# Decoder's first layer: a third PSUM bank in the ring of the row maxima, and GpSimd's constant fills in pieces

**Trace summary.** The page is one execution under the profiler, slowest core; times in us unless marked ns, Lnnn a source line. Parts: engine busy times, 40 slices in busy tenths (PEclk is TensorE's granted clock), DMA queues, the critical chain, the costliest instruction groups (busy, mean ns, idle before and its releaser), DMA issues. The chain is left out here.

```text
span 1137.2 us, 20219 instructions
## 1 busy us (share of the span) xinstructions
PE 909.1 (80%) x6211; PEld 506.2 (45%) x6277; DVE 677.7 (60%) x1860; ACT 563.1 (50%) x983; POOL 279.2 (25%) x372
## 2 busy tenths in 40 slices
PE   5567899855678999999999984385699999999861
PEld 2443344333452332232323232245377677767751
DVE  8677787235665775776776325553456666665532
ACT  2656566733575554555555654140133565455431
POOL 9859985031000000000000010001102233323333
PEclk9868999976888999999999997587799999999885
DMA  3776653134657555555555310001000000000000
GB/s 111 172 143 183 193 168 109 49 114 172 227 176 195 144 159 136 152 158 154 142 162 147 82 33 20 28 1 47 0 1 1 4 1 3 4 3 1 3 3 5
DMA packets 90988, 102.46 MB, mean 90 GB/s; under 512 B 35736, under 2 KB 60252, under 8 KB 90396
## 3 DMA queue, kind: packets, MB, share of 16 engines
q1 hardware_dynamic: 90104, 101.26, 31.5%
q10 hardware_dynamic: 804, 0.20, 0.1%
HBM read 90.27 MB, written 10.96 MB: 89 GB/s over the span
## 5 line engine op out<-in xcount | busy, mean ns | idle before, releaser
L1121 DVE CUSTOM_DVE_ANT_0 bank<-bank,x_bias,x_top 128x640 f32<-128x640 f32 x256 | 212.4, 890 | 67.0 <-PE bank L1268 66.5
L1082 ACT ACTIVATE x_work<-bank 128x512 f32<-128x512 f32 x320 | 182.6, 600 | 123.4 <-PE bank L1372 106.6
L724 POOL TENSOR_SCALAR r_zero<-r_raw 128x1024 bf16<-128x1024 int32 (+1 forms) x56 | 139.6, 2512 | 22.3 <-DMA r_raw<-in_mask_Bx1xSxS_ik 17.2
L1370 PE MATMUL bank<-x_q_aug,x_keys_x 96*128 96x512 bf16 x320 | 123.9, 387 | 9.1 <-DMA x_q_aug<-x_top_rows 8.8
L1372 PE MATMUL bank<-x_bias_T,ident_b 128*128 128x512 bf16 x292 | 112.7, 386 | 0.0
L2198 PE MATMUL bank<-Z,d_probs_T 128*128 128x128 f32 x816 | 110.2, 278 | 2.1 <-DVE d_probs_T L2175 1.1
L1266 PE MATMUL bank<-x_keys_m,x_q_aug 96*128 x256 | 103.3, 405 | 9.3 <-DVE x_top L1121 4.4
L409 ACT ACTIVATE a_work<-bank 128x512 f32<-128x512 f32 (+3 forms) x192 | 85.2, 495 | 51.1 <-PE bank L651 42.3
L1483 POOL MEMSET f_w_in<- 128x768 f32 x1 | 0.7, 739 | 417.5 <-POOLq L74 417.5
L2294 PE MATMUL bank<-ZT,d_y_T 128*128 128x512 f32 (+1 forms) x208 | 101.7, 602 | 0.7 <-ACT d_y_T L1975 0.7
L2198 PEld LDWEIGHTS bank<-Z,d_probs_T 128*128 128x128 f32 x816 | 100.3, 193 | 4.1 <-DVE d_probs_T L2175 2.3
(11 more groups left out here) (381 smaller groups left out, 1527.1 us busy)
## 6 DMA issues: line engine op xcount, KB each, us to landing
r_raw<-in_mask_Bx1xSxS_ik SPq DMA_DIRECT2D x48, 512.0 KB, 3.7
x_bias_T<-scr_bias SPq DMA_DIRECT2D x80, 256.0 KB, 2.6
x_bias<-scr_mask SPq DMA_DIRECT2D x56, 320.0 KB, 3.2
x_raw<-in_mask_Bx1xSxS_ik SPq DMA_DIRECT2D x3, 2560.0 KB, 12.0
x_keys_x<-scr_k SPq DMA_DIRECT2D x80, 48.0 KB, 1.9
scr_k<-x_k_kept SPq DMA_DIRECT2D x14, 240.0 KB, 2.3
x_keys_m<-scr_k SPq DMA_DIRECT2D x14, 240.0 KB, 2.7
Z<-in_ctx SPq DMA_DIRECT2D x5, 640.0 KB
```

Of the source, the lines that this page charges most:

```text
L724: nc.gpsimd.tensor_scalar(self.zero[:, slot, 0:b - a], self.raw[:, n % 3, 0:b - a], 0.0, None, ALU.is_equal).then_inc(self.marked, 1)
L1082: nc.scalar.activation(probs[:, n % 8, :], bank[:, 1 + n % 3, :], ACT.Exp).then_inc(exp_done, 1)
L1121: nc.vector.tensor_tensor_reduce(out=m_bank(n), in0=m_bank(n), in1=bias[:, qt, :], scale=1.0, scalar=top[:, at:at + 1], op0=ALU.add, op1=A ...
L1370: nc.tensor.matmul(out, keys_x[:AUG, kt, j, :], q_aug[:AUG, GH * g + j, b * 512:(b + 1) * 512], start=True, stop=False)
```

**Old kernel.**

| | us |
|---|---|
| median of 3 runs | 1134.6 (1134.06 to 1136.2) |
| the profiled execution, its own time | 1138.88 |
| its span | 1137.2 |
| TensorE busy (matmuls) | 909.1 (80%) |
| VectorE busy | 677.7 (60%) |
| ScalarE busy | 563.1 (50%) |
| GpSimd busy | 279.2 (25%) |
| granted clock of TensorE, mean | 0.9 of 2.4 GHz |

**Task.**

```python
def _L0_attn_ref(inputs, W_qkv, b_qkv, W_out, b_out):
    x = inputs @ W_qkv + b_qkv
    x = x.reshape(Bv, HEADS, Sv, -1)
    q, k, v = jnp.split(x, 3, axis=-1)
    scale = (2 * HIDDEN) ** (-0.5)
    qk = jnp.einsum('bhse,bhte->bhst', q, k) * scale
    mask = jnp.triu(jnp.full((Sv, Sv), -jnp.inf, dtype=qk.dtype), k=1)
    attn = jax.nn.softmax(qk + mask, axis=-1)
    sa = jnp.einsum('bhst,bhte->bhse', attn, v).reshape(Bv, Sv, -1)
    return sa @ W_out + b_out
...
x = x + _L0_attn_ref(_layernorm(x, axis=-1), L0_attn_W_qkv, ...)
x = x + _L0_xattn_ref(_layernorm(x, axis=-1), ctx_1024, ctx_1024, mask_Bx1xSxS2_ik0, ...)
... # four more blocks
```

**Patch.** The ring of the maxima has three banks (4, 5, 6) for all tiles that are issued before the step in which the exponentials begin, and the two banks 5 and 6 from there on; the wait of TensorE is for the last tile that had the same bank. GpSimd fills the constant rows of the queries and of the keys by 8 memsets each in place of one, and those of the values by 4 in place of one.

```diff
--- before.py
+++ after.py
@@ -234,8 +234,16 @@
 
             return bank[:, (4, 7, 5, 6)[t % 4], 0:3 * D]
 
+
+        def ring_bank(m):
+            return 4 + m % 3 if m < slot["m", LAG] else 5 + m % 2
+
         def ring(m):
-            return bank[:, 5 + m % 2, :]
+            return bank[:, ring_bank(m), :]
+
+        def taken(m):
+
+            return max((n + 1 for n in range(max(0, m - 3), m) if ring_bank(n) == ring_bank(m)), default=0)
 
         PICK, TURN, OUT = 8, 14, 20
         STEPS = LAG + NM + OUT + 1
@@ -316,11 +324,19 @@
             nc.gpsimd.iota(nk_i[:].rearrange("p (r i) -> p r i", i=W), pattern=[[1, R], [16, W]], base=0,
                            channel_multiplier=0).then_inc(nk_made, 1)
             pool.wait_ge(nk_made, 1)
-            nc.gpsimd.memset(queries, 0.0).then_inc(q_zeros, 1)
+
+            piece = S // 2 * 2
+            for i in range(H // 2):
+                ins = nc.gpsimd.memset(queries[:, piece * i:piece * (i + 1)], 0.0)
+            ins.then_inc(q_zeros, 1)
             pool.wait_ge(q_zeros, 1)
-            nc.gpsimd.memset(keys, minus_ones).then_inc(k_ones, 1)
+            for i in range(H // 2):
+                ins = nc.gpsimd.memset(keys[:, piece * i:piece * (i + 1)], minus_ones)
+            ins.then_inc(k_ones, 1)
             pool.wait_ge(k_ones, 1)
-            nc.gpsimd.memset(v_aug[:], 0.0).then_inc(zeroed, 1)
+            for i in range(0, H, 4):
+                ins = nc.gpsimd.memset(v_aug[:, i:i + 4], 0.0)
+            ins.then_inc(zeroed, 1)
             pool.wait_ge(zeroed, 1)
             nc.gpsimd.memset(v_aug[:, :, :, E:E + 1], 1.0).then_inc(v_ones, 1)
             scan.mark(pool)
@@ -600,8 +616,8 @@
                         pe.wait_ge(k_in, min(h + 1, 4))
                         if h >= 4:
                             pe.wait_ge(k_in_act, h - 3)
-                    if m >= 2:
-                        pe.wait_ge(m_done, m - 1)
+                    if taken(m):
+                        pe.wait_ge(m_done, taken(m))
                     nc.tensor.matmul(ring(m)[:, 0:w], q_aug[:, h, qt * P:(qt + 1) * P],
                                      k_aug[:, h, first:first + w], start=True, stop=True).then_inc(m_ps, 1)
                 i = batch_at(s)
```

**After the run.** The edit hardly moved the run time (-0.33%).

| | before | after |
|---|---|---|
| median of 20 runs, us | 1134.22 (1130.53 to 1138.27) | 1129.79 (1125.11 to 1135.25) |
| ratio after / before, 95% interval | | 0.9967 (0.9953 to 0.9980) |
| span of the profiled execution, us | 1137.2 | 1128.2 |

The kernel became 4.4 us faster in the median. The two profiled executions differ by 9 us, but about half of that is spread between executions, since the profiled one of before took 1138.88 us, 4.7 us more than its kernel's median. Where the second block has its first weights, the trace after is 4.7 us ahead (241.82 us against 246.52).

The account below looks back on a forecast made before the run. Up to 97 us it saw no engine at its limit, only a VectorE-TensorE hand-over, then nearly full TensorE. Fills 6 plus bank 3 made 9 us, capped at 5.2, less 1: 1134.6 - 4.2 = 1130.4 us, range 1126.5 to 1134.0.

Parts of the forecast that it names:

- The 4.8 us that the forecast then took off: First block: of 9 us, a cap at mask tile 15 left 5.2, and marks later by about 1 us left 4.2.
- Long fills block VectorE, pieces let it in: First block's fills: VectorE's 6.61 us mask waits on GpSimd's fill; with 0.87 us pieces, biases start 4.9 us earlier.
- the 12.6 of the forecast: First block: predicted start of VectorE's biases, near 12.6 us, 4.9 us earlier than before.
- The fills are worth 6 us at the start of the maxima: Start of the maxima: biases 4.9 us earlier, the 2.90 us cast losing another 1.4; taken as 6 us.
- The third bank is worth 3 us: Maxima of the first block: the bank removes VectorE's short idle times while TensorE turns operands; 3 us taken.
- 3 of 7.0 us: VectorE's waits at the masked maximum: 3 of 7.0 us go; waits behind splits, up to 3.0 us each, stay.
- The marks of the mask cap the gain at 5.2 us, and slip by 1 us: Mask tile 15: marked by 82.28, counted at 87.50 us, capping the gain at 5.2; delayed fills slip marks about 1 us.
- The forecast's step from 9 us down to 5.2: Before the exponentials: fills and bank make 9 us, but tile 15's mark lets only 5.2 us arrive.
- TensorE carries the rest to the end: From the exponentials on: the full TensorE carries the remaining 4.2 us to the kernel's end.
- 6 + 3, cut to 4.2: First block: 6 us from fills plus 3 from the bank, cut by the 5.2 us cap and 1 us slip.

Follow-up runs that it names:

- the two traces of before: The kernel before, unchanged, was traced a second time beside its first profiled execution; the second trace measured 1132.97 us.

**Why the forecast time was met, and which of its terms were not.**

The forecast was 1130.4 us, 4.2 us less than before; the median became 1129.79 in place of 1134.22 us, ratio 0.9967 (0.9953 to 0.9980). **The main cause of the gain is the third bank of the ring.** Alone, with the fills in one memset each, it took 1129.51 us, ratio 0.9959 (0.9941 to 0.9977), as much as both parts together. The fills in pieces alone took 1133.91 us, ratio 1.0003 (0.9982 to 1.0025): no gain that the runs can see. (The traces alone would not have told the two apart: the last outputs of the first block came at 231.06 us with the bank alone and at 231.51 with the pieces alone, while the medians differ by 4.4 us. Where the rest of that difference lies was not found.)

That the sum came out is partly luck. The fills were put at 6 us and brought 2.2. The 4.8 us that the forecast then took off, for a limit and for later marks, were not lost there: 5.7 us had arrived when the first group's maxima were turned, and 1.6 us of it went later, at a wait that the forecast did not have. In what follows a count is TensorE's product that counts the marks of one mask tile, and it waits for GpSimd's mark of that tile; the turned maxima are the product that turns the first group's maxima for their DMA.

- *Long fills block VectorE, pieces let it in.* Right in its mechanism. VectorE's mask of 128x128 took 6.61 us with one memset, 3.19 with two pieces and 0.60 with eight; with one and with two pieces it ended within 0.1 us of the memset that it had met. The biases began at 13.38 us in place of 17.47, 0.8 us later than the 12.6 of the forecast, since VectorE waited for the projections until then. An addition with one operand in PSUM was not held (1.07 us for two, in the middle of a fill), and one with both in SBUF took 0.68 us during the fills, but 1.56 us before, when it met the start of GpSimd's marking, which reads SBUF. The Trainium skill, page "SBUF — State Buffer", section "Who interferes with whom", says that the pair of ports that VectorE and GpSimd share is an exclusive lock for the whole instruction, taken by copies, casts and tensor_scalar in their two-port modes, and by a second SBUF operand only against a GpSimd instruction that reads. For the memsets this case's traces agree: what met one ended with it. For the marking they differ: the addition of 1.56 us began 0.02 us behind the start of a marking of 3.06 us (21.77 to 24.83) and ended at 23.35, long before it, and the same addition took 0.68 us where it began in the later part of a marking. So here GpSimd's tensor_scalar held VectorE only near its start, and the measurement decides.
- *The fills are worth 6 us at the start of the maxima.* This is the term that failed. The first tile of the maxima was 7.6 us early (23.39 us against 30.95), but TensorE's next instructions are the counts of mask tiles 0 and 1, and GpSimd marks these only after all the fills, from 23.58 us, 1.8 us later than before. They waited 2.65 and 2.38 us, and the second tile came at 29.40 in place of 31.56: 2.2 us. The forecast had looked for the counts as a limit only at tile 15, at the other end of the stretch. What shows the cause is a pair of kernels with the counts of the first 36 tiles put some steps later: with the fills in pieces 1125.54 us, ratio 0.9916 (0.9884 to 0.9948), without the pieces 1129.93 us, 0.9965 (0.9948 to 0.9982). The same pieces are worth 4.4 us where the counts are out of the way, and nothing that the runs can see where they are not; the later counts without the pieces gain nothing either.
- *The third bank is worth 3 us.* Slightly small. From the second tile to the turned maxima of the first group the two traces of before took 57.97 and 58.20 us and the kernel with only the pieces 57.49; all five kernels with three banks took 53.85 to 54.97. That is 3 to 4 us. With the bank alone VectorE's waits at the masked maximum, where the forecast took 3 of 7.0 us, fell to 3.9 between 30 and 90 us, while its waits for ScalarE's splits grew from 3.4 to 5.2. The granted clock doesn't explain the gain: it was 0.77 and 0.74 from 30 to 90 us in the two traces of before and 0.74 with the bank alone. The long waits behind the splits of the later heads stayed, as forecast: with three banks TensorE still stands up to 3.7 us there.
- *The marks of the mask cap the gain at 5.2 us, and slip by 1 us.* The cap was nearly reached, and with the right reason: tile 15 was marked by 81.99 us, 0.3 us earlier than in the first trace of before and 0.8 later than in the second, though the marking began 1.8 us later; GpSimd had stood idle for 2.54 us until the tile's load landed. So the slip of 1 us, which the forecast took off to come to 4.2, isn't seen. 2.2 us from the pieces and 3.5 from the bank made 5.7 at the turned maxima (83.82 in place of 89.53), and the count of tile 15 was 0.4 us short of a wait. The forecast's step from 9 us down to 5.2 by this cap was not what happened: the missing time was gone at the first two counts.
- *TensorE carries the rest to the end.* This term failed too. In the trace the lead was 6.2 us at the third group's maxima and 4.6 at the last outputs of the block; TensorE waited 1.51 us for the rows of the third group to land. The same wait, 1.28 to 1.51 us, stands in the four traces with the fills in pieces or halves, and in none of the four with single memsets. In the four with the wait there was more traffic around the rows: their first product came 5.0 to 5.2 us after the issue of their DMA, and in the 5 us behind the issue the DMA engines moved 162 to 175 GB/s. In the other four it came 3.5 us after the issue without a wait, beside 120 to 122 GB/s. That a load of the mask in their way is the cause fits, but no kernel was run to show it. The trace with only the pieces is 4.9 us ahead at the third group's maxima and 3.3 at the block's end, of which the timed runs leave at most 2 us.

**What to carry to other kernels.**

When one engine's start moves forward, list every wait that stands in program order between its first instruction and the point that matters, the first ones above all: an engine takes its instructions in order, so a small side task whose producer has not moved (here the count of a mask tile) hands back the gain at once. A part that measures nothing alone can be worth about half of a later change; test the parts in pairs with the suspected wait moved away before one is thrown out. And a sum that comes out doesn't show that its terms are right: here 6 + 3, cut to 4.2, stood for 2.2 + 3.5, less 1.6 on the way.

**What the runs showed of the hardware that was not expected.**

- A fill in eight pieces takes longer than in one: 8.02 against 6.92 us for the keys while VectorE casts beside it, 7.42 against 6.92 for the queries while it does little. The whole of the fills ended 1.8 us later, which counted here, because the marks follow.
- GpSimd's marking (tensor_scalar, 128x1024, 2.77 us) held VectorE only near its start. The addition of 128x512 with both operands in SBUF, 0.69 us with nothing beside it, ended 1.58 us after the start of the marking in each of the 13 cases of the eight traces in which it began 0.01 to 0.77 us behind that start and was held. It took 0.67 to 0.69 us in every case in which it began over 1 us behind it. In two more early cases it was not held, and the marking took 3.32 and 3.63 us instead. Two lines of the trace of before:

```profile
21.79 1.56 DVE L435 TENSOR_TENSOR a_work<-a_work 128x512 f32<-128x512 f32 x1
...
24.33 0.68 DVE L442 TENSOR_TENSOR a_work<-a_work 128x512 f32<-128x512 f32 x1
```

- One small DMA among large ones, the rows of the first group's maxima, took very different times from its issue to the first product that waited for it: 5.7 and 3.3 us in the two kernels with single memsets and three banks, issued at 87.79 and 87.61 us, as these lines of PE's timelines show (the bank alone, then with the later counts). So what lies behind it can't be read from single traces to better than 2 us.

```profile
93.49 0.31 PE L660 MATMUL bank<-a_upper,ident_b 128*128 128x128 bf16 x1 [4.77 <-DMA a_q_aug<-a_top_rows]
```

```profile
90.89 0.38 PE L656 MATMUL bank<-a_q_aug,a_k_aug 128*128 128x512 bf16 x1 [2.35 <-DMA a_q_aug<-a_top_rows]
```
